# Second attention's sums in three f32r passes, the first image's weights turned by VectorE and DMAs, and new instruction orders

## The edit

The context sums of the second attention no longer take float32 matmuls with the exponentials as the stationary operand. Exponentials and normed tokens are split into high and low f32r parts, and each tile is six matmuls of 512 columns with the tokens stationary, so that the sums come out by channel. They are then copied by ScalarE (`read_context`), turned by TensorE (`turn_context`) and added by VectorE from a slot. The high part of the exponentials is made by ScalarE for images 0 and 1 and by VectorE for images 2 and 3; the low part by GpSimd, but for the odd tiles of image 3, which VectorE makes. Raw exponentials keep three tiles, the split ones four, in place of eight raw tiles. Image 0's weights are turned as those of the other images. The first queries are handed on by halves. The expert weights are split by GpSimd, no longer by VectorE. All orders, and USES, are written anew; SUMS stays. The core of the diff (`e1_low`, `x1_low`, `split_weight` ahead of `exp0` are GpSimd's; the orders are shown for the opening alone):

```diff
+RING = 4
+RAW = 3
+TILES = [(n, t) for n in range(BATCH) for t in range(T)]
+HIGH = {"ACT": [(n, t) for n, t in TILES if not (n >= 2)], "DVE": [(n, t) for n, t in TILES if n >= 2]}
+LOW = {"POOL": [(n, t) for n, t in TILES if not (n == 3 and t % 2 == 1)], "DVE": [(n, t) for n, t in TILES if n == 3 and t % 2 == 1]}
...
-        e1 = sb("e1", [P, T, N])
-        raw_gate, raw_up = e1[:, T - 2, 0:Q * P], e1[:, T - 2, Q * P:2 * Q * P]
-        raw_shared = e1[:, T - 1, 0:P]
-        qkv_sb = e1[:, T - 1, P:P + 3 * C].rearrange("p (a c) -> p a c", a=3)
-        proj_sb, projT = (e1[:, T - 1, P + i * C:P + (i + 1) * C] for i in (3, 4))
+        e1 = sb("e1", [P, RAW, N])
+        raw_gate, raw_up = e1[:, 1, 0:Q * P], e1[:, 1, Q * P:2 * Q * P]
+        raw_shared = e1[:, 2, 0:P]
+        qkv_sb = e1[:, 2, P:P + 3 * C].rearrange("p (a c) -> p a c", a=3)
+        proj_sb, projT = (e1[:, 2, P + i * C:P + (i + 1) * C] for i in (3, 4))
...
-        x1 = [sb(f"x1_{i}", [P, T, C]) for i in range(2)]
+        x1 = sb("x1", [P, T, C])
+        x1_hi, x1_lo = sb("x1_hi", [P, T, C], F32R), sb("x1_lo", [P, T, C], F32R)
+        e1_hi, e1_lo = sb("e1_hi", [P, RING, N], F32R), sb("e1_lo", [P, RING, N], F32R)
...
+        def wait_turned(eng, *use):
+            i = TURNED.index(use)
+            if i > 0:
+                name, n = TURNED[i - 1]
+                slot, before = place(n, name)
+                eng.wait_ge(slot_filled[slot], before + 1)
+
+        def wait_context(eng, n, t):
+            if t < T - 1:
+                eng.wait_ge(context_step, n * (T - 1) + t + 1)
+            else:
+                eng.wait_ge(total_filled[K - 1], SUM_PLACE["context", n] + 1)
+
+        def wait_split(eng, parts, done, n, t):
+            for by in parts:
+                if (n, t) in parts[by]:
+                    eng.wait_ge(done[by], parts[by].index((n, t)) + 1)
...
+            def e1_low(n, t):
+                i = T * n + t
+                wait_split(eng, HIGH, e1_hi_done, n, t)
+                if i >= RING:
+                    wait_context(eng, *divmod(i - RING, T))
+                eng.tensor_tensor(e1_lo[:, i % RING, :], e1[:, i % RAW, :], e1_hi[:, i % RING, :].bitcast(F32),
+                                  ALU.subtract)\
+                   .then_inc(e1_lo_done["POOL"], 1)
+
+            def x1_low(n):
+                eng.wait_ge(x1_hi_done, n + 1)
+                eng.tensor_tensor(x1_lo[:, :, :], x1[:, :, :], x1_hi[:, :, :].bitcast(F32), ALU.subtract)\
+                   .then_inc(x1_lo_done, 1)
+
+            def split_weight(i):
+                if i == 0:
+                    eng.wait_ge(weights_loaded, 16 * WEIGHT_LOADS)
+                    eng.memset(router_high[:, 1, :].bitcast(F32), 0.0)
+                    eng.tensor_copy(router_high[:, 0, :], router_sb[:, :])
+                raw, hi, lo = [
+                    (router_sb[:, :], router_parts[:, 0, :], router_parts[:, 1, :]),
+                    (raw_gate, gate_hi[:, :], gate_lo[:, :]), (raw_up, up_hi[:, :], up_lo[:, :]),
+                    (raw_shared, shared_hi[:, :], shared_lo[:, :])][i]
+                eng.tensor_copy(hi, raw).then_inc(weights_split, 1)
+                eng.wait_ge(weights_split, 2 * i + 1)
+                eng.tensor_tensor(lo, raw, hi.bitcast(F32), ALU.subtract).then_inc(weights_split, 1)
...
             def exp0(n, t):
                 slot, before = place(n, "scores", t)
                 eng.wait_ge(max_done, n * T + t + 1)
-                if n == 0 and t > 1:
-                    turned, turns = place(0, "turned", t - 2)
-                    eng.wait_ge(slot_filled[turned], turns + 1)
-                if n == 1 and t < 2:
-                    turned, turns = place(0, "turned", T - 2 + t)
-                    eng.wait_ge(slot_filled[turned], turns + 1)
-                if (n - 1) * T + t > 1:
-                    eng.wait_ge(blocks_done, (n - 1) * T + t - 1)
+                i = n * T + t - 2
+                if i >= 0:
+                    eng.wait_ge(blocks_done, i + 1)
                 eng.activation(e0[:, t % 2, :], whole(slot), ACT.Exp, bias=negmax[:, t:t + 1],
                                accum_out=den[:, t:t + 1]).then_inc(slot_read[slot], 1)
 
-            def read_turned(t):
-                slot, before = place(0, "turned", t)
-                eng.wait_ge(slot_filled[slot], before + 1)
-                copy(e0T[:, t * N:(t + 1) * N], whole(slot)).then_inc(slot_read[slot], 1)
-
             def read_attended(n, k):
-                if n > 0:
-                    slot, before = place(n - 1, "attended")
-                    eng.wait_ge(slot_filled[slot], before + 1)
+                wait_turned(eng, "attended", n)
                 eng.wait_ge(total_filled[k], SUM_PLACE["attended", n] + 1)
-                copy(attended[:, cols(k)], total[k][:, :]).then_inc(total_read[k], 1)
+                copy(by_channel[:, cols(k)], total[k][:, :]).then_inc(total_read[k], 1)
+
+            def read_context(n, k):
+                wait_turned(eng, "context", n)
+                eng.wait_ge(total_filled[k], SUM_PLACE["context", n] + 1)
+                copy(by_channel[:, cols(k)], total[k][:, :]).then_inc(total_read[k], 1)
 
             def exp1(n, t):
                 slot, before = place(n, "gram", t)
-                if n == 0 and t == T - 2:
+                i = T * n + t
+                raw = e1[:, i % RAW, :]
+                if i == 1:
                     eng.wait_ge(weights_split, WEIGHT_PARTS)
-                if n > 0 and t < T - 1:
-                    eng.wait_ge(context_step, (n - 1) * (T - 1) + t + 1)
-                if n > 0 and t == T - 1:
-                    eng.wait_ge(total_filled[K - 1], SUM_PLACE["context", n - 1] + 1)
+                if i >= RAW:
+                    wait_split(eng, LOW, e1_lo_done, *TILES[i - RAW])
                 eng.wait_ge(slot_filled[slot], before + 1)
-                eng.activation(e1[:, t, :], whole(slot), ACT.Square).then_inc(slot_read[slot], 1)
+                eng.activation(raw, whole(slot), ACT.Square).then_inc(slot_read[slot], 1)
                 eng.wait_ge(slot_read[slot], before + 1)
-                eng.activation(e1[:, t, :], e1[:, t, :], ACT.Exp, accum_out=e1_rows[:, n % 2, t:t + 1])\
-                   .then_inc(e1_done, 1)
+                eng.activation(raw, raw, ACT.Exp, accum_out=e1_rows[:, n % 2, t:t + 1]).then_inc(e1_done, 1)
+
+            def e1_high(n, t):
+                i = T * n + t
+                if i >= RING:
+                    wait_context(eng, *divmod(i - RING, T))
+                eng.wait_ge(e1_done, i + 1)
+                copy(e1_hi[:, i % RING, :], e1[:, i % RAW, :]).then_inc(e1_hi_done["ACT"], 1)
...
-            def query_hi(n):
+            def query_hi(n, *halves):
                 slot, before = place(n, "query")
-                eng.wait_ge(slot_filled[slot], before + 1)
-                eng.activation(u_hi[:, :], whole(slot), ACT.Identity, bias=qk_bias[:, 0:1]).then_inc(u_hi_done, 1)
+                part = slice(halves[0] * CHUNK, (halves[-1] + 1) * CHUNK)
+                if n == 0 and halves == (0,):
+                    eng.wait_ge(first_query_half, 1)
+                else:
+                    eng.wait_ge(slot_filled[slot], before + 1)
+                eng.activation(u_hi[:, part], whole(slot)[:, part], ACT.Identity, bias=qk_bias[:, 0:1])\
+                   .then_inc(u_hi_done, len(halves))
...
+                    if n == 0 and k == 0:
+                        last.then_inc(first_query_half, 1)
...
             def scores(n, t):
-                if t == 0:
+                if n == 0 and t == 0:
+                    eng.wait_ge(first_u_half, 1)
+                elif t == 0 or n == 0 and t == TK:
                     query, queries_before = place(n, "query")
...
-                if n == 0:
-                    turned, before = place(0, "turned", t)
-                    eng.wait_ge(slot_read[turned], before + 1)
-                    exps = e0T[:, t * N:(t + 1) * N].rearrange("p (m a j) -> p m a j", m=T, a=QUADS)
-                else:
-                    pair = moved(n, t // 2)
-                    eng.wait_ge(shuffled[pair % 2], 16 * MOVES * (pair // 2 + 1))
-                    exps = by_query[:, t]
+                pair = moved(n, t // 2)
+                eng.wait_ge(shuffled[pair % 2], 16 * MOVES * (pair // 2 + 1))
+                exps = by_query[:, t]
                 for m in range(T):
                     last = eng.matmul(total[k][:, tile(j)].rearrange("p (a j) -> p a j", a=QUADS), values[:, m, :], exps[:, m],
                                       start=(m == 0), stop=(m == T - 1))
                 if j == TK - 1:
                     last.then_inc(total_filled[k], 1)
...
-            def turn_weights(t):
-                scored, before = place(0, "scores", t)
-                eng.wait_ge(slot_read[scored], before + 1)
-                slot = fill(0, "turned", t)
-                for m in range(T):
```

(206 more changed lines are left out.)

656 lines of the change are left out of this document (383 added, 273 removed).

## The program it belongs to

```python
h = group_norm(x, gn_w, gn_b).reshape(B, C, H * W)          # B 32, C 128, H * W 1024, float32
q, k, v = split(einsum('oc,bcn->bon', qkv_w, h) + qkv_b, 3, axis=1)
attn = softmax(einsum('bcn,bcm->bnm', q, k) * C ** -0.5)     # first attention
h = einsum('oc,bcn->bon', proj_w, einsum('bcm,bnm->bcn', v, attn)) + proj_b
x = x + h
t = to_tokens(x)                                             # (32, 1024, 128)
y = layernorm(t)                                             # second attention
yn = y / norm(y)
s = einsum('bid,bjd->bij', yn, yn)
t = t + einsum('bij,bjd->bid', softmax(s * s), y)
z = layernorm(t)                                             # experts
shared_out = silu(z @ shared_gate) * (z @ shared_up) @ shared_down
combine = top 2 of softmax(z @ router), 8 experts            # the others are 0
routed = sum over e of combine[:, e] * ((silu(z @ W_gate[e]) * (z @ W_up[e])) @ W_down[e])
return from_tokens(t + shared_out + routed)
```

## Baseline

| what | value |
|---|---|
| time, median of 3 | 366.7 us (365.61 to 367.77) |
| the profiled execution's own time | 368.29 us |
| its span, slowest core (cores: 355.7 to 366.6) | 366.6 us |
| TensorE busy (PE) | 348.2 us, 95% |
| VectorE busy (DVE) | 235.5 us, 64% |
| ScalarE busy (ACT) | 178.4 us, 49% |
| GpSimd busy (POOL) | 58.0 us, 16% |
| chain that ended last, by engine | PE 84%, DVE 9%, ACT 2%, POOL 2%, DMA 2% |
| granted clock of TensorE, mean of the slowest core | 0.977 |
| granted clock from 220 to 260 us, from 300 to 340 us | 0.96, 0.83 |
| granted clock from 322 to 336 us | 0.51 |
| VectorE's row maximum of a tile (L1256), mean | 1.217 us |
| TensorE's longest waits | 3.3 us at the start, 3.0 and 1.4 us before L949 |

### Its profile

The page is one execution under the profiler, slowest core; times in us unless marked ns, Lnnn a source line. Parts: engine busy times, 40 slices in busy tenths (PEclk is TensorE's granted clock), DMA queues, the critical chain, the costliest instruction groups (busy, mean ns, idle before and its releaser), DMA issues.

```text
span 366.6 us, 6185 instructions; the slowest of 8 cores (355.7 to 366.6 us)
## 1 busy us (share of the span) xinstructions
PE 348.2 (95%) x2301; PEld 313.8 (86%) x2301; DVE 235.5 (64%) x593; ACT 178.4 (49%) x258; POOL 58.0 (16%) x56
## 2 busy tenths in 40 slices
PE   5799999999999989999999999998999999799996
PEld 4688998988998989888989989886999998599786
DVE  2576697987897777469456867766216347845443
ACT  1475842486567223467447123378536764232220
POOL 2020002310311420060300110061000100700050
PEclk9999999999999999999999998999999999956999
DMA  3350116537346340460334371660000002600361
GB/s 93 86 128 0 60 30 148 133 81 174 93 101 145 78 116 0 111 125 2 93 75 92 89 171 32 94 169 29 29 2 4 0 2 68 164 3 29 109 155 57
DMA packets 27630, 29.02 MB, mean 79 GB/s; under 512 B 7184, under 2 KB 20944, under 8 KB 27600
## 3 DMA queue, kind: packets, MB, share of 16 engines
q1 hardware_dynamic: 22400, 22.53, 25.7%
q10 hardware_dynamic: 5200, 6.10, 7.0%
HBM read 13.80 MB, written 2.23 MB: 44 GB/s over the span
## 4 chain that ended last, share of the span: by engine, by line
PE 84%; DVE 9%; ACT 2%; POOL 2%; DMA 2%; issue 1%; SPq 0%; DVEq 0%; POOLq 0%; ACTq 0%
PE total L938 15%; PE total L893 13%; PE total L992 8%; PE slot L819 8%; PE slot L820 8%; PE slot L822 8%; PE slot L813 4%; PE slot L815 4%; PE slot L814 4%; DVE normed L1477 2%; PE total L988 2%; PE slot L903 2%; DMA image<-in_x 2%; PE slot L866 1%; PE slot L962 1%; PE slot L960 1%
## 5 line engine op out<-in xcount | busy, mean ns | idle before, releaser
L893 PEld LDWEIGHTS total<-e0T,values 128*128 128x128 f32 x512 | 61.3, 196 | 1.1
L893 PE MATMUL total<-e0T,values 128*128 128x128 f32 x512 | 61.9, 279 | 0.0
L938 PEld LDWEIGHTS total<-x,e 128*128 128x128 f32 x512 | 59.7, 192 | 1.2
L938 PE MATMUL total<-x,e 128*128 128x128 f32 x512 | 60.3, 275 | 0.0
L1256 DVE TENSOR_REDUCE negmax<-slot 128x1 f32<-128x1024 f32 x32 | 38.8, 1217 | 21.2 <-PE slot L822 20.7
L549 ACT ACTIVATE e<-slot,negmax 128x1024 f32<-128x1024 f32 x32 | 35.6, 1114 | 30.7 <-DVE negmax L1256 28.8
L573 ACT ACTIVATE e<-slot 128x1024 f32<-128x1024 f32 x32 | 32.7, 1021 | 23.1 <-PE slot L822 22.9
L992 PE MATMUL total<-routed_down,e0T 128*128 128x128 f32 x256 | 35.8, 297 | 1.4 <-POOL e0T L450 1.4
L992 PEld LDWEIGHTS total<-routed_down,e0T 128*128 128x128 f32 x256 | 33.7, 209 | 3.5 <-POOL e0T L450 1.8
L575 ACT ACTIVATE e<-e 128x1024 f32<-128x1024 f32 x32 | 33.9, 1060 | 1.0
L599 ACT ACTIVATE silu<-slot 128x512 f32<-128x512 f32 x32 | 19.1, 599 | 31.4 <-PE slot L815 29.4
(11 more groups left out here) (175 smaller groups left out, 609.9 us busy)
## 6 DMA issues: line engine op xcount, KB each, us to landing
e0T<-blocks SPq DMA_DIRECT2D x168, 64.0 KB, 2.0
e0T<-combine_scratch SPq DMA_DIRECT2D x16, 256.0 KB, 6.1
e0T<-combine_scratch ACTq DMA_DIRECT2D x16, 256.0 KB, 4.8
image<-in_x SPq DMA_DIRECT2D x8, 256.0 KB, 4.2
imageT<-in_x_tokens SPq DMA_DIRECT2D x4, 512.0 KB, 6.0
out<-tokens SPq DMA_DIRECT2D x8, 256.0 KB, 2.0
e0T<-blocks ACTq DMA_DIRECT2D x24, 64.0 KB, 2.3
e<-in_L_ffn_W_gate SPq DMA_DIRECT2D x1, 256.0 KB, 6.2
```

The source lines that it names most:

```text
L893: last = eng.matmul(total[k][:, tile(j)].rearrange("p (a j) -> p a j", a=QUADS), values[:, m, :], exps[:, m], start=(m == 0), stop=(m == T ...
L938: last = eng.matmul(total[k][:, tile(j)], e1[:, t, tile(i)], x1[n % 2][:, t, :], start=(t == 0 and j == 0), stop=(t == T - 1 and j == TK - ...
```

## Expected

TensorE, busy 95% of the span, was taken to bound the kernel. 366.7 - 15 (TensorE) + 4 - 1 (opening) + 2 (longer chain) = 357, less 3 for clock: 354 us, range 344 to 364 us.

## Measured

The edit cost 8.8% of the run time.

The changed kernel took 400.4 us (median; 397.6 to 406.3) against 367.2 us for the kernel before: 1.088 times, with a 95% interval of 1.071 to 1.105. Run again, on a second chip, it took 396.5 us, 1.068 times (1.063 to 1.074) the kernel before on that chip. Every ratio is against the kernel before on the same chip, and where a kernel has executions in which no die ran behind the other at a lower clock, the ratio goes by these alone and can be smaller than the median suggests. In all six executions of the first group some cores had a mean granted clock of 0.87 to 0.91, in the second group in two of four; the other two took 392.3 and 393.8 us, and 1.068 is their ratio. In the profiled executions such cores show a long stretch at a granted clock of 0.81.

What follows compares the result with a forecast made beforehand.

Steps and rivals of the forecast that it cites:

- TensorE's work falls by 15 us: On TensorE: context sums some 12 us less, image 0's transposes 8.0 us less, turning the sums 5.0 us more; net 15 less.
- GpSimd's 2.43 us a tile stay under the 2.8 us that its products take, so it costs nothing: Second attention's low parts: 32 GpSimd subtractions, 78 us on 58 us, spread over the run, each shorter than its TensorE products.
- VectorE and ScalarE have room: ScalarE gets 16 high copies of about 1.0 us, VectorE some 35 us of work; both were said to have room.
- the 2 us allowed for the longer chain: Before the last two expert stages, sums are copied (0.6 us), turned and only then added: an estimated 2 us more.
- The opening gives back 4 us of idle time less 1 us: Opening: VectorE's row maxima and turns for image 0 add 4 us of idle time; queries by halves save 1 us.
- Shorter waits give 3 us of clock back: From 300 to 340 us, at a granted clock of 0.83, shorter waits may give some back: 3 us off.
- The strongest way to the other side: Images 2 and 3: split exponentials and longer turns leave gaps, TensorE's clock falls to 0.51, near 371 us; slower 0.09.

## Looking back

### Why the prediction was wrong

The main cause of the slowdown is GpSimd's work on the low parts, what is left of the exponentials and tokens when their high f32r parts are taken off: 28 subtractions of 1,024 columns at 2.5 us and four for the tokens. It was taken for work in the background, on an engine with room. Two runs show its price from both sides. With most of it cut and nothing else touched, the changed kernel stood at 1.013 times the kernel before instead of 1.068 (these two on different chips, each against the kernel before on its own; on the chip of the first, a changed kernel with only the opening put back stood at 1.056). And 28 subtractions of 1,024 columns put into the kernel before, on a tile of constants and with a result that nobody reads, made that 1.033 times as long. TensorE waits only 2.7 us for the low parts themselves.

The forecast was 354 us. The changed kernel took 393 us in the executions in which no core kept a low clock for long, and 372 us with most of the low parts cut. So the subtractions account for about 21 of the 39 us between, and about 18 us belong to the steps on the hand-overs, the opening and the clock below.

- *TensorE's work falls by 15 us.* Right. A tile of the sums went from 1.75 to 1.36 us, the 64 transposes are gone, 32 others came, and the work at full clock fell by 15.6 us.
- *GpSimd's 2.43 us a tile stay under the 2.8 us that its products take, so it costs nothing.* This is the step that failed. The rate was right (2.5 us), the side effect was left out: beside a GpSimd subtraction, VectorE's operations that read two tiles of SBUF, copy or scale there could stand until it was over. An operation on eight columns went from 0.15 to 2.2 us in the worst place. Over the eight cores, VectorE's 1,024-column casts of the exponentials took 1.15 us each on average and 0.72 us with most of the low parts cut, and its 128-column scalings for the second norm 0.58 us against 0.48 before the change. Row maxima, which read PSUM (1.21 us), and block transposes (1.23 us) stayed as they were. The Trainium skill's page SBUF — State Buffer, section Who interferes with whom, states the like: VectorE and GpSimd share a pair of ports under an exclusive lock, copies, casts and scalings can take the whole pair for the length of an instruction, a VectorE instruction with two SBUF inputs contends with a GpSimd one that reads SBUF, and a tensor_reduce does not contend. The rows for casts, scalings, two-input operations and row maxima agree.
- *VectorE and ScalarE have room.* In busy share yes (VectorE went from 64% to 72% on the slowest cores), in the place that counts no. The stalls lie in the chains that hand one stage to the next: norm and cosines, copy of the sums, their turn, the second norm. On a core that kept no low clock TensorE waited 9.0 us for the second norm (1.4 before the change) and 4.3 us for the copied sums, and mean idle time rose from 15.9 to 38.6 us. With most of the low parts cut these waits were still 6.8 and 1.7 us, and mean idle time 28.0 us: the 2 us allowed for the longer chain were several times too few, GpSimd aside.
- *The opening gives back 4 us of idle time less 1 us.* Too small as well. Idle time in the first 100 us was 14.4 us, mean of the eight cores, and 6.5 us before the change. VectorE's row maxima and transposes were foreseen, the queue was not: image 0 adds 64 issues of block moves (52 on one queue, about 0.6 us each), and that queue is 12% of the chain that ended last on a core that kept no low clock. With the old opening put back the changed kernel was at 1.056 instead of 1.068.
- *Shorter waits give 3 us of clock back.* Wrong in sign, since the waits grew longer. During the 3.3 us wait near 125 us the granted clock fell from 1.00 to 0.50, the lower of its two levels (1.2 of 2.4 GHz), and was back at 1.00 at 133 us; such drops follow other waits too. With most of the low parts cut the wait at this place was 0.79 us and the clock stayed at 1.00. Clock lost rose from 4.6 us to 22.1 us on average, and to 14.0 us on a core without the long stretch told of below. With spare matmuls put into the waits it was 8.0 us, and the kernel, in spite of 55 matmuls more, at 1.046.
- *The strongest way to the other side* named gaps in images 2 and 3 behind the split of the exponentials and clock lost behind them, 371 us. It had the effect right in kind, gaps and then a low clock. It blamed the order of split parts, put the gaps too late (the first stands at 125 us, in image 0's sums) and made them far too small.

On top of that, some cores kept a granted clock of 0.81 for a long time, in the profiled execution cores 0 and 1 from about 140 to 300 us, with matmuls of 512 columns 0.26 us apart instead of 0.23. These cores ended 12 to 17 us later than the others of their die and set the time where they occurred: 1.088 with them, 1.068 without. The Trainium skill's page TensorE: Matmul & The Clock Gate, Part 1, names a clock of 13/16, which is 0.81, as a current limit of a whole die once three of its cores run dense matmuls. The level agrees. That it takes the whole die does not in this execution, where cores 2 and 3 stood at 1.00 for most of that stretch while cores 0 and 1 were at 0.81; in two of the six executions of this group all four cores of the die had a mean clock of 0.87 to 0.91. On one chip none of the four kernels profiled, the one with spare matmuls in its waits included, showed it, and what starts it stays open.

Open too is how GpSimd's price divides between VectorE standing still and GpSimd's own small operations (powers, low parts of the next image) coming later in its queue. The wait of 3.3 us near 125 us is the first kind: two operations on eight columns took 4.45 us together there and 0.34 us with the low parts cut. With each subtraction in four pieces the stalls were shorter, but GpSimd had 16 us more to do, and the kernel gained no more than the uncertainty (1.061 against 1.068).

What is left of the loss with the low parts cut, 1.013 with 15 us less TensorE work, lies in the opening, the added copy and turn, and the orders. The run with the float32 sums put back but the new opening and orders kept was at 1.036: opening and orders together are no gain by themselves. The orders were not tried alone.

### What to carry to other kernels

Price work moved to GpSimd by what VectorE must do meanwhile, not by GpSimd's free time: look for small VectorE operations with two SBUF operands, copies and scalings in the chain between stages, and reckon that each may last until the GpSimd instruction beside it is over. On a kernel bound by TensorE, see that every hand-over between stages still has matmuls to cover it before counting a saving in matmuls: here 15.6 us of work saved came with 22.7 us more idle time, and waits of a few microseconds were paid again in granted clock. Count DMA issues on a queue (here about 0.6 us each) before turning data with small moves.

### What the hardware showed that was not expected

- A VectorE operation on 128x8 elements lasted 2.19 us beside a GpSimd subtraction, 0.17 us without; the means of row maxima from PSUM and of block transposes changed by less than 0.01 us.
- In a wait of 3.3 us TensorE's granted clock fell from 1.00 to 0.50 and stayed there for some 6 us; with a wait of 0.79 us at the same place it stayed at 1.00.
- Two cores of a die held 0.81 for some 150 us while the two others ran at 1.00 for most of that time.
